# Four conv layers on one core: squares added on GpSimd, another order of the first stage, k parts dimension-major, tail in token pairs

## The edit

GpSimd adds the two halves of the squares, and the norm sum on TensorE takes one product. TensorE, ScalarE and VectorE work through the conv stage and the first q and k tiles in another order, and the V tiles are spread over the later tiles. Parts of the first half are stored tile by tile. The columns of k's weights are permuted, so that k lies dimension-major in DRAM and one copy fills a k stack. TensorE gets three unused products ahead of attention. At the end a partition holds two neighbouring tokens, and ScalarE's queue issues half of the loads.

```diff
@@ sync
-            for s in range(2):
-                store_parts(0, s, 0, T - CH, 2 * NCH - 3 + s)
-            for s in range(2):
-                store_parts(0, s, T - CH, T, 2 * NCH - 1 + s)
+            for n in range(2 * NCH):
+                sp.wait_ge(part3, n + 1)
+                store_parts(0, n % 2, n // 2 * CH, (n // 2 + 1) * CH)
@@ load_stack
-                for a in range(PARTS):
-                    k_src = bass.AP(part_dram.tensor, row + C * PARTS * T + a * T, [[PARTS * T, D], [0, PARTS], [1, T]])
-                    sp.dma_start(k_stack[a * PARTS * D:(a + 1) * PARTS * D, i, :], k_src).then_inc(stack_in[i], 16)
+                sp.dma_start(k_stack[:, i, :], bass.AP(part_dram.tensor, (C + half * P) * PARTS * T + r * T,
+                                                       [[RH * T, PARTS * D], [0, PARTS], [1, T]])).then_inc(stack_in[i], 16)
@@ store_parts
+                row, part = ((PARTS * T, T), (T, P * T))[s]
+                sp.dma_start(bass.AP(part_dram.tensor, (s * C + h * P) * PARTS * T + lo, [[row, P], [part, PARTS], [1, hi - lo]]),
@@ sync, end
-                for k in range(TOP):
-                    sp.dma_start(y_back[k][:, H * b:H * (b + 1)],
-                                 y_dram[k * T + b * N:k * T + (b + 1) * N].rearrange("(t p) c -> p t c", p=P)
-                                 ).then_inc(y_in[b], 16)
+                sp.dma_start(y_back[0][:, H * b:H * (b + 1)], y_dram[b * N:(b + 1) * N].rearrange("(p t) c -> p t c", p=P)
+                             ).then_inc(y_in[b], 16)
@@ gpsimd
+            for c in range(NCH):
+                pool.wait_ge(sq_done, c + 1)
+                sq = [work[:, h * T + c * CH:h * T + (c + 1) * CH] for h in range(H)]
+                nc.gpsimd.tensor_tensor(sq[0], sq[0], sq[1], ALU.add).then_inc(sq_sum, 1)
@@ scalar
+            nc.scalar.activation(k_wT_sb[:].rearrange("p (d r) -> p d r", d=D), view(qkv_sb, P, [[1, D], [D, RH]]), ACT.Copy
+                                 ).then_inc(k_turned, 1)
...
+            for b in range(B):
+                act.dma_start(y_back[1][:, H * b:H * (b + 1)], y_dram[T + b * N:T + (b + 1) * N].rearrange("(p t) c -> p t c", p=P)
+                              ).then_inc(y_in[b], 16)
@@ vector, the order of the conv stage
-            gram_rows(0)
-            second_half(0, 1, NCH - 1)
-            for t in range(1, NCH):
-                floor_of_norms(t)
-                correlations(t - 1)
...
+            floor_of_norms(1)
+            correlations(0)
+            floor_of_norms(2)
+            gram_rows(1)
+            turned_correlations(0)
+            floor_of_norms(3)
+            gram_rows(2)
+            correlations(1)
+            add_conv(0)
+            gram_rows(3)
...
@@ tensor, norms
-                for h in range(H):
-                    last = nc.tensor.matmul(bank(NORM_BANK), ones_sb[:], work[:, h * T + c * CH:h * T + (c + 1) * CH],
-                                            start=(h == 0), stop=(h == H - 1))
-                last.then_inc(n2_done, 1)
+                nc.tensor.matmul(bank(NORM_BANK), ones_sb[:], work[:, c * CH:(c + 1) * CH], start=True, stop=True
+                                 ).then_inc(n2_done, 1)
@@ tensor, the order of the conv stage
-            for t in range(1, NCH):
-                norms(t)
-                conv_features(t, 0)
-                if t >= 3:
-                    group_norm(1, t - 3)
-                gram(t)
-                turn_correlations(t - 1)
-                conv_features(t, 1)
-                conv_correlations(t - 1)
...
+            norms(1)
+            conv_features(1, 1)
+            norms(2)
+            gram(1)
+            turn_correlations(0)
+            norms(3)
+            gram(2)
+            conv_correlations(0)
+            gram(3)
+            conv_features(2, 0)
...
@@ tensor, q and k tiles, and ahead of attention
+                for m in V_TILES[n]:
+                    normed(1, m // 2)
...
+            def keep_busy(b, n):
+                for _ in range(n):
+                    nc.tensor.matmul(bank(b), ones_sb[:], view(ones_sb, 0, [[0, TPC], [1, P]]), start=True, stop=True)
...
             pe.wait_ge(rest_done, 2 * H * NCH)
+            keep_busy(0, 3)
             attention_steps(pe, attention_step)
```

More of the change, by code:

```diff
@@ L88, in conv_stack_kernel @@
         qkv_sb = sb("qkv_sb", [P, 3, P])
-        qk_bias_sb = sb("qk_bias_sb", [P, 2])
+        qk_bias_sb = sb("qk_bias_sb", [P, 3])
+        k_wT_sb = sb("k_wT_sb", [P, P])
         v_bias_sb = sb("v_bias_sb", [P, D])
@@ L168, in conv_stack_kernel @@
         v_all = work[:, :].rearrange("p (t c) -> p t c", t=TILES)
-        GN_BANK = (5, 5, 7, 7)
+        GN_BANK = (0, 5, 7, 7)
         QK_TILES = [(s, c) for half in range(H) for c in range(NCH) for s in (2 * half, 2 * half + 1)]
-        QK_BANK = [2 + n % 2 if n < 2 * NCH else n % 4 for n in range(2 * H * NCH)]
+        QK_BANK = [2 + n % 2 if n < 4 else n % 4 for n in range(2 * H * NCH)]
         NORM_BANK = 5
+        V_COUNT = (0, 1, 0, 1, 1, 1, 1, 1, 1, 1, 1, 1, 1, 1, 2, 2)
+        V_TILES = [range(sum(V_COUNT[:n]), sum(V_COUNT[:n + 1])) for n in range(2 * H * NCH)]
+        RH = P // D
         def gn_calls(k, c):
@@ L195, in conv_stack_kernel @@
         dve_chain, act_chain = sem("dve_chain"), sem("act_chain")
-        sq_done, n2_done, n2_floor, rn_done, fn_done = (sem(n) for n in ("sq_done", "n2_done", "n2_floor", "rn_done", "fn_done"))
+        sq_done, sq_sum, n2_done, n2_floor, rn_done = (sem(n) for n in ("sq_done", "sq_sum", "n2_done", "n2_floor", "rn_done"))
+        k_turned = sem("k_turned")
         gram_done, gram_row = sem("gram_done"), sem("gram_row")
@@ L263, in conv_stack_kernel @@
         block = ctx.enter_context(nc.Block())
-        FIRST, CONV, LATER = 3, 4, 9
+        FIRST, CONV, LATER = 3, 4, 10
         @block.sync
@@ L276, in _ @@
                         sp.dma_start(dst, src).then_inc(conv_in, 16)
-            later = ((qkv_sb[:], qkv_blocks.rearrange("s p o -> p s o")), (qk_bias_sb[:], qk_bias), (v_bias_sb[:], v_bias),
+            later = ((qkv_sb[:], qkv_blocks.rearrange("s p o -> p s o")), (qk_bias_sb[:, 0:2], qk_bias), (qk_bias_sb[:, 2:3], bass.AP(qk_bias.tensor, 1, [[2, D], [2 * D, RH], [1, 1]])), (v_bias_sb[:], v_bias),
                      (gram_wT_sb[:], gram_wT.rearrange("h p o -> p h o")), (gamma_sb[:], gamma),
@@ L281, in _ @@
             for dst, src in later:
-                sp.dma_start(dst, src).then_inc(consts_in, 16)
+                sp.dma_start(dst, src, allow_slow_non_contiguous=True).then_inc(consts_in, 16)
             sp.wait_ge(pool_init, 2)
@@ L300, in load_stack, with store_parts @@
             def load_stack(g, i):
-                row = (g * HPG + i) * D * PARTS * T
-                sp.dma_start(q_stack[:, i, :], bass.AP(part_dram.tensor, row, [[0, PARTS], [T, D * PARTS], [1, T]])
+                head = g * HPG + i
+                half, r = head // RH, head % RH
+                sp.dma_start(q_stack[:, i, :], bass.AP(part_dram.tensor, head * D * PARTS * T, [[0, PARTS], [T, D * PARTS], [1, T]])
                              ).then_inc(stack_in[i], 16)
-                for a in range(PARTS):
-                    k_src = bass.AP(part_dram.tensor, row + C * PARTS * T + a * T, [[PARTS * T, D], [0, PARTS], [1, T]])
-                    sp.dma_start(k_stack[a * PARTS * D:(a + 1) * PARTS * D, i, :], k_src).then_inc(stack_in[i], 16)
-            def store_parts(h, s, lo, hi, n):
-                sp.wait_ge(part3, n)
-                sp.dma_start(bass.AP(part_dram.tensor, (s * C + h * P) * PARTS * T + lo, [[PARTS * T, P], [T, PARTS], [1, hi - lo]]),
+                sp.dma_start(k_stack[:, i, :], bass.AP(part_dram.tensor, (C + half * P) * PARTS * T + r * T,
+                                                       [[RH * T, PARTS * D], [0, PARTS], [1, T]])).then_inc(stack_in[i], 16)
+            def store_parts(h, s, lo, hi):
+                row, part = ((PARTS * T, T), (T, P * T))[s]
+                sp.dma_start(bass.AP(part_dram.tensor, (s * C + h * P) * PARTS * T + lo, [[row, P], [part, PARTS], [1, hi - lo]]),
                              parts[h][:, s, :, lo:hi]).then_inc(parts_out[2 * h + s], 16)
-            for s in range(2):
-                store_parts(0, s, 0, T - CH, 2 * NCH - 3 + s)
-            for s in range(2):
-                store_parts(0, s, T - CH, T, 2 * NCH - 1 + s)
+            for n in range(2 * NCH):
+                sp.wait_ge(part3, n + 1)
+                store_parts(0, n % 2, n // 2 * CH, (n // 2 + 1) * CH)
             for n in range(2):
-                sp.wait_ge(parts_out[n], 32)
+                sp.wait_ge(parts_out[n], 16 * NCH)
             for i in range(HPG):
@@ L323, in _ @@
             for s in range(2):
-                store_parts(1, s, 0, T, 4 * NCH - 1 + s)
+                sp.wait_ge(part3, 4 * NCH - 1 + s)
+                store_parts(1, s, 0, T)
             for n in range(2, 4):
@@ L488, in _ @@
```

(141 more changed lines are left out.)

7 lines of the change are left out of this document (3 added, 4 removed).

## The program it belongs to

```python
def L0(feature):                      # 5 x 5 local self-correlation, then a 1 x 1 conv
    norm = sqrt(sum(feature * feature, axis=1, keepdims=True))
    fn = feature / maximum(norm, 1e-12)
    fp = pad(fn, 2 on each side of y and x)
    corr = stack([sum(fp[:, :, r:h+r, c:w+c] * fn, axis=1) for c in range(5) for r in range(5)], axis=1)
    return relu(einsum('oc,bchw->bohw', conv_w, concatenate([feature, corr], 1)) + conv_b)

def L1(x):                            # 32 heads of 8 dimensions; softmax over the batch
    qkv = einsum('brnd,ed->brne', heads(x), w_qkv) + b_qkv
    q, k, v = split(qkv, 3, axis=-1)
    attn = softmax(einsum('brnd,brmd->brnm', q, k), axis=0)
    return einsum('brnm,brmd->brnd', attn, v)

x = x + L0(gn(x)); x = x + L1(gn(x))
x = x + L2(gn(x))                     # channel Gram matrix
x = x + L3(gn(x))                     # 8 experts, the best 2 for each token
```

## The kernel as it stood

| | |
|---|---|
| median of 3 runs | 654.94 us (652.09 to 654.96) |
| profiled execution, its own time | 652.48 us |
| its span in the trace | 650.7 us |
| busy: TensorE, VectorE, GpSimd, ScalarE | 563.1, 476.3, 385.1, 322.2 us |
| GpSimd's weighting, L371 | 128 x 2134 ns, 272.7 us |
| GpSimd's part subtraction, L365, last two in the chain | 0.93 and 1.15 us |
| TensorE's wait for `k_stack`, ended just ahead of the first scores at 101.7 us | 9.4 us |
| granted TensorE clock, 90 to 100 us, 100 to 110 us, 110 to 120 us | 0.85, 0.50, 0.63 |
| DMA engines, 630 to 640 us | 0.97 busy, 302 GB/s |
| part of the chain that ended last: GpSimd L371 | 39% |

### Its profile

One profiled execution on the slowest core, in us unless ns is written; L12 is line 12 of the kernel. 1 busy time (PEld: TensorE's weight loads), 2 busy tenths in 40 slices (PEclk: granted clock), 3 DMA queues, 4 the chain that ended last, 5 costly groups with the idle time before them and its releaser, 6 DMA issues.

```text
span 650.7 us, 13039 instructions
## 1 busy us (share of the span) xinstructions
PE 563.1 (87%) x4540; PEld 359.0 (55%) x4541; DVE 476.3 (73%) x845; ACT 322.2 (50%) x687; POOL 385.1 (59%) x240
## 2 busy tenths in 40 slices
PE   3899667999999999999999996689973999999944
PEld 1555346655555555555555553679862565655633
DVE  5547865999999999999999995584866334333325
ACT  2533572677676767677676764232232333333310
POOL 2000371999999999999999997140005566666420
PEclk9998795899999999999999999699955999999985
DMA  6111066133233323333233200000032222222239
GB/s 207 55 47 33 2 224 257 74 105 115 85 90 104 100 85 89 101 101 95 81 97 103 58 1 3 1 1 1 2 122 46 71 87 90 83 82 90 65 106 323
DMA packets 34693, 56.58 MB, mean 87 GB/s; under 512 B 8693, under 2 KB 23438, under 8 KB 34382
## 3 DMA queue, kind: packets, MB, share of 16 engines
q1 hardware_dynamic: 30462, 45.26, 22.3%
q0 software_dynamic: 3744, 10.39, 5.2%
q10 hardware_dynamic: 432, 0.20, 0.1%
HBM read 38.43 MB, written 17.40 MB: 86 GB/s over the span
## 4 chain that ended last, share of the span: by engine, by line
POOL 40%; PE 36%; issue 9%; DVE 8%; DMA 2%; ACT 2%; SPq 1%; POOLq 1%; another core or an unknown queue 0%; DVEq 0%
POOL e_ring L371 39%; PE ps L1336 11%; PE ps L1352 5%; PE ps L1290 2%; PE ps L1092 2%; PE ps L1268 2%; PE ps L1281 2%; PE ps L1122 2%; PE ps L1081 2%; DVE stats L652 1%; PE ps L1228 1%; PE ps L1328 1%; PE ps L1344 1%; SPq L349 1%; PE ps L1068 1%
## 5 line engine op out<-in xcount | busy, mean ns | idle before, releaser
L371 POOL TENSOR_TENSOR e_ring<-e_ring,x_hat 128x1024 f32<-128x1024 f32 x128 | 272.7, 2134 | 35.8 <-ACT x_hat L545 23.6
L535 ACT ACTIVATE e_ring<-ps 128x1024 f32<-128x1024 f32 x128 | 131.1, 1024 | 94.8 <-PE ps L1175 94.8
L792 DVE TENSOR_REDUCE m_bf<-ps 128x128 bf16<-128x1024 f32 x128 | 157.0, 1227 | 10.4 <-PE ps L1166 10.4
L799 DVE TENSOR_REDUCE x_hat<-e_ring 128x128 f32<-128x1024 f32 x128 | 156.4, 1222 | 2.3 <-ACT e_ring L535 2.1
L1166 PE MATMUL ps<-q_stack,k_stack 72*128 72x128 bf16 x1024 | 139.0, 319 | 9.4 <-DMA k_stack<-qk_parts 9.4
L1166 PEld LDWEIGHTS ps<-q_stack,k_stack 72*128 72x128 bf16 x1024 | 103.9, 133 | 35.9 <-issue 35.9
L1175 PE MATMUL ps<-m_bf,ident_neg 128*128 128x512 bf16 x256 | 80.5, 397 | 13.4 <-DVE m_bf L792 5.8
L1189 PE MATMUL ps<-e_ring,v_slot 128*32 128x128 f32 x2048 | 85.4, 283 | 3.6 <-POOL e_ring L371 3.6
L1189 PEld LDWEIGHTS ps<-e_ring,v_slot 128*32 128x32 f32 x2048 | 49.8, 108 | 57.5 <-issue 52.6
L1336 PE MATMUL ps<-w_sb,e_ring 128*128 x156 | 75.4, 607 | 1.2 <-issue 1.2
L406 POOL DMA_INDIRECT pair_rows<-scratch,slot_y x39 | 38.5, 986 | 41.9 <-DVE scratch L1026 28.4
(11 more groups left out here) (150 smaller groups left out, 685.1 us busy)
## 6 DMA issues: line engine op xcount, KB each, us to landing
q_stack<-qk_parts SPq DMA_DIRECT2D x32, 288.0 KB
k_stack<-qk_parts SPq DMA_DIRECT2D x96, 96.0 KB
w_sb<-in_w13T_dram SPq DMA_DIRECT2D x16, 256.0 KB, 6.7
qk_parts<-scratch SPq DMA_DIRECT2D x2, 1536.0 KB, 19.1
qk_parts<-e_ring SPq DMA_DIRECT2D x2, 1152.0 KB, 5.5
x_res<-in_x_dram SPq DMA_DIRECT2D x8, 256.0 KB, 3.9
w_sb<-in_w2T_dram SPq DMA_DIRECT2D x8, 256.0 KB, 6.7
token_rows<-work SPq DMA_DIRECT2D x4, 512.0 KB, 3.0
```

Of the source, the lines that this page charges most:

```text
L371: nc.gpsimd.tensor_tensor(ev, ev, view(x_hat, CH + (u % RS) * P, [[0, BQ], [1, P], [0, 2]]), ALU.mult).then_inc(norm_done, 1)
L535: nc.scalar.activation(e_ring[:, u % ER, :], score_banks(v), ACT.Exp).then_inc(exp_done, 1)
L792: nc.vector.tensor_reduce(m_bf[:, u % 2], by_position(score_banks(v).rearrange("p a c -> p (a c)")), AXY, ALU.max).then_inc(max_done, 1)
L799: nc.vector.tensor_reduce(s_sum[:, u % 2], by_position(e_ring[:, u % ER, :]), AXY, ALU.add).then_inc(sum_done, 1)
```

## On the chip

Change in run time: -1.6%.

The changed kernel takes 643.05 us (median of 4 runs, 641.82 to 644.20) where the kernel before takes 653.71 us (4 runs): a ratio of 0.9838, 95% interval 0.9803 to 0.9873. That lies in the range given, near its likeliest value. The profiled execution took 641.82 us, its span 639.8 us.

The account below looks back on a forecast made before the run. The prediction took TensorE (24 to 55 us), the wait for attention's stacks ahead of GpSimd, and the tail's issues and loads to bound the kernel: 654.9 - 3 - 5 - 2 = 644.9 us, predicted as 645 us, range 639.5 to 650.5.

Parts of the forecast that it names:

- The start of attention: Wait for the stacks ahead of attention: stores, loads and TensorE's clock together bring GpSimd's start 5 us forward.
- earlier stores: First half's stores ahead of attention: sent by chunk, the last one lands about 2.5 us sooner.
- fewer issues: Stack loads on SyncE ahead of attention: two issues in place of four give back 1.4 us.
- spread and clock: Stack loads ahead of attention: better spread rows and a TensorE idle for less time add an estimated 1.5 us.
- All of it reaches the end: From GpSimd's start in attention onward: all of the 5 us won there should reach the kernel's end.
- GpSimd then runs without pause: In attention, after its start: GpSimd has no pauses, the reason why all 5 us should reach the end.
- The conv stretch: From 24 to 55 us, chain almost wholly on TensorE: shorter norm sums and the new order count for 3 us.
- three norm products of 0.95 us: Norm sums on TensorE in the conv stretch: one of two products per chunk goes, 2.9 us for three chunks.
- The tail: Sixteen load issues and last landing at the end: two queues and 2 KB rows end it 2 us sooner.
- the prediction's 638.0 us: In the tail before the change: the time until which sixteen issues fill SyncE, from 629.2 us.
- Busy DMA engines: In the tail: DMA engines are 97% busy, so only 2 us were counted.
- The strongest way to the other side: Conv stretch: VectorE waits for bands and norms, TensorE at half clock; 14 us lost against 7 won, 662 us; slower 0.04.

## Review

### Why the prediction was right, and where its reason was not

The main cause of the measured gain is the earlier start of attention. GpSimd's 128 weightings (the products of the exponentials with the normalising factors), 273 us of work in a stretch of 292 to 293 us, begin 8.1 us earlier (102.27 in place of 110.35 us) and end 9.2 us earlier. Of the 8.1 us, 2.7 us come from the stage before, which ends earlier, and 5.4 us from a shorter way from its end, GpSimd's last part subtraction, to the first weighting. Most of those 5.4 us come from the path of the q and k parts through DRAM into the stacks. With the stores and the copies of that path put back alone the ratio to the kernel before was 0.9924 (0.9895 to 0.9952) in place of 0.9838 (0.9803 to 0.9873), about half of the gain gone, and the 9.58 us from last subtraction to first weighting became 12.78 us; before the change they were 14.98 us. (The same stretch reads 7.80 to 10.86 us in the four traces with the new path, so that its length is known to some 2 us only.) The other 2.2 us were not taken apart; the three unused products ahead of attention have a share in them.

*The start of attention, 5 us foretold, 5.4 us found.* The sum came out; its terms (2.5 us for earlier stores, 1.4 us for fewer issues, 1.5 us for spread and clock) were sized unevenly. Stores sent tile by tile: the first load is issued 3.4 us earlier against the last part subtraction (7.38 us ahead of it in place of 3.96 us). With the stores alone put back the lead was 3.67 us again and the stretch to the first weighting 13.56 us. Two issues in place of four, and better spread rows: from the first load's issue to the first scores it became 9.32 us from 10.26 us, 0.9 us. This 0.9 us is not told apart from scatter, as five traces with one copy of k read 8.93 to 10.26 us and three with three copies 9.42 to 10.26 us; a gain of the 1.4 us foretold for the issues is not shown. The clock: from first scores to first weighting 7.64 us in place of 8.68 us, 1.0 us. Without the three unused products that part was 8.67 us again.

*All of it reaches the end.* That held: from the first weighting to the last landing of the experts' results in DRAM both kernels need 518 us (518.74 and 518.27). That GpSimd then runs without pause was put too strongly: some 20 us of its stretch are gaps, before and after.

*The conv stretch, 3 us foretold, 2.7 us found, and the step under it failed.* The prediction counted three norm products of 0.95 us taken off a TensorE that bounds the stretch, as if the additions on GpSimd brought the time and the new order only had to do no harm. Alone, the additions brought nothing: in the old order the kernel took 1.0019 (0.9983 to 1.0055) of the kernel before, and the stretch ended at 95.50 us in place of 95.37 us. Three norms became 2.4 us shorter there, but TensorE began one of them 0.65 us later, as it stood 3.0 us for an addition, then ran its next products 1.5 us longer at a granted clock of 0.63 (26 to 30 us, where it was 1.00 before), and waited another 0.3 us for VectorE. The new order with two norm products and without the additions was no gain in that stretch either: it ended at 97.06 us, and the kernel's ratio was 0.9932 (0.9901 to 0.9963). Only both together end it at 92.69 us, and at 93.41 to 93.67 us in three further traces of the same conv stage, so that 1.7 to 2.7 us were won; a fourth, with a slow read, ended later and is told below. The reading that fits these traces is that the new order puts other products into the waits, which fills TensorE so far that two products for a norm no longer fit. The order of the conv, of the first q and k tiles and of the V tiles was changed at once, and which of these fills the gaps was not tried apart.

*The tail, 2 us foretold, 2.4 us found.* (The last of the sixteen issues before the change ends at 638.6 us; the prediction's 638.0 us is about where it starts, which changes nothing.) Busy DMA engines were given as the reason to count little, and longer rows and a second queue as the gain. With the sixteen loads back on one queue and the longer rows kept, the tail took 21.03 us, against 19.26 us with two queues and 21.61 us before. The second queue carries most of it, and with it the issuing is shorter: all sixteen loads are issued within 4.1 us in place of 8.6 us. From 2 to 8 us behind the first issue the loads move 320 to 343 GB/s with one queue and 352 to 406 GB/s with two, and from 8 us on both move 376 to 398 GB/s; in that first part the DMA engines are 0.85 or more busy with one queue too, so their busy share did not tell what was to be gained. The Trainium skill, page "DMA: Bandwidth & Descriptors", section "Issuing engines are not separate DMA queues", says that DMAs of all issuing engines run on the same 16 DMA engines and that issuing from several saves only the time of issuing. The trace agrees in so far as the tail won less (1.8 us) than the issuing (4.5 us).

*The strongest way to the other side.* It would have had VectorE wait for bands (the rows read back through DRAM) and TensorE fall to half clock in the new order. Something of it came. In one trace a band read took 4.32 us in place of 2.40 us, VectorE waited 3.8 us for it, and the conv stretch ended at 98.73 us, with a granted clock of 0.63 between 40 and 44 us. It is not the usual case: of 32 such reads in eight traces this is the only one above 2.5 us. And in the changed kernel TensorE's granted clock is 0.51 between 60 and 70 us, half of full speed (1.2 of 2.4 GHz), where it was 0.98 before; but there the chain runs on VectorE and ScalarE and holds none of TensorE's work, so that this slow stretch costs nothing that the trace shows.

### What to carry to other kernels

Where a chain is solid on one engine, work taken off that engine pays only as far as the next wait behind it: look in the trace for what each later product is waiting for. Here the lighter work and the new order paid only together. Ahead of a long stage that runs at a fixed pace on one engine, the last store, the first load and the issues between them can be worth their full time; send stores out as the parts come ready. A DMA queue that issues many transfers in a row can bound a tail in which the DMA engines look busy.

### What the runs showed of the hardware

The stacks (72 rows for each head, read back from DRAM) load slowly, and one copy of k in place of three raised their rate without bringing them clearly sooner. While they load, the DMA engines are 0.41 to 0.46 busy and move 121 to 145 GB/s before the change (95 to 101 us), 0.66 to 0.68 and 170 to 190 GB/s after it (89 to 93 us), against 427 GB/s a little later, with the stores of the second half (107 to 110 us before the change). The copies make this difference: the changed kernel with its stores put back moves 186 to 203 GB/s (93 to 97 us), and with the three copies put back as well 119 to 145 GB/s (97 to 103 us). Yet from the first load's issue to the first scores it took 8.93 to 10.26 us with one copy and 9.42 to 10.26 us with three. The Trainium skill, page "DMA: Bandwidth & Descriptors", section "Why a DMA increments its semaphore by 16 and not by 1", says that a DMA is spread over as many engines, up to 16, as divide the slowest dimension of both its sides. By that rule, as an estimate from the dimensions as the kernel writes them, the q stack (72 rows from a source with 3 outside) runs on 3 engines and the k stack on 12 in place of 8. The busy shares agree in kind for k; no run here changed the dimensions of the q stack, and whether it is what holds the first scores is not shown.

The unused products seem to move the half clock more than they remove it. In the changed kernel the first sixteen score products take 1.92 us, and the next pair of products on TensorE, which subtracts the maximum from the scores, 1.03 us. In the kernel with all loads of the tail on one queue, which is the same program up to the tail, those scores also take 1.92 us, but the subtraction stays at 0.61 us, and one of 1.03 us comes only at 106 us. The stretch from the last part subtraction to the first weighting was 9.58 us and 7.80 us.
